# GRU steps: fewer waits ahead of the low parts on VectorE, and another order of two groups of gate products on TensorE

## What was changed

On VectorE the wait for NEW_HIGH ahead of NEW_LOW goes, and the wait for SUM_HIGH ahead of SUM_LOW; the wait on the instruction behind each of them stays (its semaphore new_ready is now called both_new). On TensorE the candidate's NEW_HIGH products move behind the reset gate's KEPT_LOW products, so that these, with their wait, come directly behind the reset gate's NEW_HIGH products.

```diff
--- before.py
+++ after.py
@@ -417,7 +417,7 @@
         r_summed, n_summed, z_summed = s.sem("r_summed"), s.sem("n_summed"), s.sem("z_summed")
         reset_ready, keep_ready, tn_ready = s.sem("reset_ready"), s.sem("keep_ready"), s.sem("tn_ready")
         renew_ready, rn_ready, cand_ready = s.sem("renew_ready"), s.sem("rn_ready"), s.sem("cand_ready")
-        kept_ready, new_ready = s.sem("kept_ready"), s.sem("new_ready")
+        kept_ready, both_new = s.sem("kept_ready"), s.sem("both_new")
 
         def two(x):
             return x.rearrange("p (k b) -> p k b", k=2)
@@ -491,14 +491,12 @@
                     dve.wait_ge(renew_ready, t + 1)
                     dve.wait_ge(tn_ready, t + 1)
                     dve.tensor_tensor(hp[:, 1 - b, NEW_HIGH, :], renew[:, b, :], tn[:, b, :], ALU.mult).then_inc(new_high, 1)
-                    dve.tensor_tensor(new[:, b, :], renew[:, b, :], tn[:, b, :], ALU.mult).then_inc(new_ready, 1)
-                    dve.wait_ge(new_high, t + 2)
-                    dve.wait_ge(new_ready, t + 1)
+                    dve.tensor_tensor(new[:, b, :], renew[:, b, :], tn[:, b, :], ALU.mult).then_inc(both_new, 1)
+                    dve.wait_ge(both_new, t + 1)
                     dve.tensor_tensor(hp[:, 1 - b, NEW_LOW, :], new[:, b, :], hp[:, 1 - b, NEW_HIGH, :], ALU.subtract).then_inc(new_low, 1)
                     dve.wait_ge(kept_ready, t + 1)
                     dve.tensor_tensor(hp[:, 1 - b, SUM_HIGH, :], new[:, b, :], kept[:, b, :], ALU.add).then_inc(sum_high, 1)
                     dve.tensor_tensor(state[:, t + 1, :, :], two(new[:, b, :]), two(kept[:, b, :]), ALU.add).then_inc(h_ready, 1)
-                    dve.wait_ge(sum_high, t + 2)
                     dve.wait_ge(h_ready, t + 2)
                     dve.tensor_tensor(two(hp[:, 1 - b, SUM_LOW, :]), state[:, t + 1, :, :], two(hp[:, 1 - b, SUM_HIGH, :]), ALU.subtract).then_inc(sum_low, 1)
                     dve.tensor_tensor(held[:, 1 - b, :], new[:, b, :], kept[:, b, :], ALU.add).then_inc(held_ready, 1)
@@ -533,9 +531,9 @@
                     gate(ps_n, 2, b, KEPT_HIGH)
                     pe.wait_ge(new_high, t + 1)
                     gate(ps_r, 1, b, NEW_HIGH)
-                    gate(ps_n, 2, b, NEW_HIGH)
                     pe.wait_ge(kept_low, t + 1)
                     gate(ps_r, 1, b, KEPT_LOW)
+                    gate(ps_n, 2, b, NEW_HIGH)
                     pe.wait_ge(new_low, t + 1)
                     gate(ps_r, 1, b, NEW_LOW).then_inc(r_summed, 1)
                     gate(ps_n, 2, b, KEPT_LOW)
```

## The computation

```python
def step(h, xz):                       # 196 steps, h is 16 x 192
    h_zrn = h @ Wh.T + bh
    x_z, x_r, x_n = jnp.split(xz, 3, axis=-1)
    h_z, h_r, h_n = jnp.split(h_zrn, 3, axis=-1)
    z = jax.nn.sigmoid(x_z + h_z)
    r = jax.nn.sigmoid(x_r + h_r)
    ncand = jnp.tanh(x_n + r * h_n)
    h_new = (1.0 - z) * ncand + z * h
    return (h_new, h_new)
```

## Where the time went without the edit

| | us |
|---|---|
| median of 3 runs (lowest, highest) | 1788.25 (1785.23, 1801.72) |
| span of the profiled execution | 1796.6 |
| first and last KEPT_LOW of the 196 steps (L570) start at | 105.5 and 524.7 |
| TensorE (PE) busy from 300 to 400 us | 83.59 |
| VectorE (DVE) busy from 300 to 400 us | 79.94 |
| ScalarE (ACT) busy from 300 to 400 us | 37.61 |
| GpSimd (POOL) busy from 300 to 400 us | 23.07 |
| granted TensorE clock from 300 to 400 us | 0.50 |

### Profiler output for the unedited kernel

The page is one execution under the profiler, slowest core; times in us unless marked ns, Lnnn a source line. Parts: engine busy times, 40 slices in busy tenths (PEclk is TensorE's granted clock), DMA queues, the critical chain, the costliest instruction groups (busy, mean ns, idle before and its releaser), DMA issues. The chain is left out here.

```text
span 1796.6 us, 51708 instructions
## 1 busy us (share of the span) xinstructions
PE 1485.9 (83%) x19315; PEld 1272.1 (71%) x19315; DVE 1269.7 (71%) x4444; ACT 973.4 (54%) x1990; POOL 855.0 (48%) x1080
## 2 busy tenths in 40 slices
PE   4868888888876888889977999899998697888978
PEld 4757777777765776767755667678774586777766
DVE  7877787877778567879956684544446646888974
ACT  3633333333344567889924234555543556888972
POOL 2712222222235056879952111456551416787984
PEclk9955555555558889999986589899995798999998
DMA  3000000000002596667215204322225468666712
GB/s 87 1 20 4 4 5 4 4 4 4 4 3 83 171 257 151 147 156 161 58 48 173 98 24 151 125 81 86 83 73 153 144 159 254 166 147 150 146 29 58
DMA packets 72178, 165.21 MB, mean 92 GB/s; under 512 B 17938, under 2 KB 43162, under 8 KB 69436
## 3 DMA queue, kind: packets, MB, share of 16 engines
q1 hardware_dynamic: 66556, 149.05, 31.3%
q0 software_dynamic: 5376, 12.85, 2.3%
HBM read 93.84 MB, written 67.42 MB: 90 GB/s over the span
## 5 line engine op out<-in xcount | busy, mean ns | idle before, releaser
L1080 POOL TENSOR_TENSOR l_arena<-l_arena,l_arena 98x784 fp32r<-98x784 f32 x192 | 358.4, 1872 | 91.3 <-ACT l_arena L1328 79.0
L514 PE MATMUL gru_ps_r<-gru_hp,gru_wp 128*128 128x16 f16 x3920 | 200.1, 176 | 68.1 <-DVE gru_hp L489 68.1
L514 PEld LDWEIGHTS gru_ps_r<-gru_hp,gru_wp 128*128 128x128 f16 x3920 | 150.8, 106 | 88.5 <-DVE gru_hp L489 88.5
L567 POOL TENSOR_TENSOR gru_kept<-gru_keep,l0s_state 128x32 f32<-128x32 f32 x196 | 49.3, 251 | 305.4 <-ACT gru_keep L582 305.4
L1388 DVE TENSOR_REDUCE l_ps<-l_ps 98x4 f32<-98x784 f32 x192 | 187.5, 977 | 9.1 <-PE l_ps L1159 3.2
L514 PE MATMUL gru_ps_n<-gru_hp,gru_wp 128*128 128x16 f16 x3920 | 191.1, 174 | 0.0
L1197 PE MATMUL l_ps<-l_arena,l_arena 128*66 128x196 f32 x768 | 162.1, 264 | 20.9 <-POOL l_arena L1080 20.1
L580 ACT ACTIVATE gru_reset<-gru_ps_r,gru_unscale 128x32 f32<-128x32 f32 x196 | 56.4, 288 | 216.8 <-PE gru_ps_r L514 216.8
L1325 ACT ACTIVATE l_arena<-l_ps 98x784 fp32r<-98x784 f32 x192 | 158.4, 825 | 4.6
L1328 ACT ACTIVATE l_arena<-l_ps 98x784 f32<-98x784 f32 x192 | 157.0, 818 | 0.0
L1198 PE MATMUL l_ps<-l_arena,l_arena 128*66 128x196 f32 x768 | 155.0, 255 | 0.0
(11 more groups left out here) (389 smaller groups left out, 4568.9 us busy)
## 6 DMA issues: line engine op xcount, KB each, us to landing
l_arena<-qk SPq DMA_DIRECT2D x96, 294.0 KB
qk<-l_arena SPq DMA_DIRECT2D x48, 392.0 KB, 9.0
rel<-l_arena SPq DMA_DIRECT2D x24, 686.0 KB
l_arena<-rel SPq DMA_DIRECT2D x48, 343.0 KB
qk<-l_arena SPq DMA_DIRECT2D x12, 784.0 KB, 7.9
l_arena<-in_experts_dram SPq DMA_DIRECT2D x8, 1152.0 KB, 7.6
l_arena<-x SPq DMA_DIRECT2D x24, 294.0 KB, 5.3
l_arena<-x SPq DMA_DIRECT2D x24, 196.0 KB, 3.1
```

The costliest lines, as they stand in the source:

```text
L514: last = pe.matmul(out[:, b, B * m:B * m + B], wp[:, wi, g, m, :], hp[:, b, part, B * k:B * k + B], start=False, stop=True, skip_group_che ...
L1080: pool.tensor_tensor(pl[g % LOWS][:TH, :, :], p32[:TH, g % 2, :, :], ph[:TH, g % 4, :, :].bitcast(f32), ALU.subtract).then_inc(pl_ready, 1)
```

## Timing with the edit

New time over old: 1.0075, so slower.

| | before | after |
|---|---|---|
| median of 5 runs (lowest, highest), us | 1788.25 (1785.23, 1801.72) | 1805.14 (1801.47, 1806.12) |
| span of the profiled execution, us | 1796.6 | 1804.3 |
| first and last KEPT_LOW of the steps start at, us | 105.5, 524.7 | 104.6, 532.9 |
| a usual GRU step, us | 2.150 | 2.187 |
| steps over 2.4 us | 0 of 195 | 6 of 195 |

The changed kernel is slower: the ratio of its time to the time before is 1.0075, 95% interval 1.0043 to 1.0108 (the two medians alone give 1.0094). In the profiles the steps take 9.1 us more from first to last (428.3 against 419.2 us, start to start of the kept product), and the layers behind them take the same time. The step lengths in the table are distances between starts of GpSimd's kept product. A usual step of the kernel before is the mean of two lengths, 2.147 and 2.153 us, between which its steps alternate.

The account below looks back on a forecast made before the run. The prediction took TensorE as pacer of each GRU step, in a loop of L489, 50 matmuls and the update-gate sigmoid. 1788 + 4 (new stall) - 0 (VectorE's waits) = 1792 us, range 1781 to 1804.

Parts of the forecast that it names:

- the sum of 4 us: Over the 196 GRU steps: a new TensorE stall of 0.02 us each adds 4 us, VectorE's removed waits save 0.
- the loop of L489, 50 products and the update-gate sigmoid: In each GRU step: L489, 50 small matmuls, sigmoid, L489 set the time; only what lengthens or shortens this loop counts.
- The new stop at the kept low part: TensorE in each GRU step: wants GpSimd's kept low part at 402.43, gets it at 402.45; 0.02 us, 4 us in all.
- VectorE's two waits bring nothing: Ahead of NEW_LOW and SUM_LOW: NEW_LOW's chain starts hundredths of a microsecond earlier, but TensorE never visibly waits for it; counted 0.
- the new-low products hide nothing: TensorE's new-low products had no visible wait before, so the six matmuls now ahead of them hide nothing; counted 0.
- the forecast's way to a faster end: An unlisted 0.03 us stall on the new low part, removed by the earlier VectorE chain, gives 1782 us; no own chance.
- The rival of 1808 us: TensorE sees the kept low part 0.1 us later than wanted, 20 us over 196 steps; slower by over 1%: 0.10.

## Review

### Why the prediction was right in kind and too small in size

The forecast was 1792 us, about no change, within 1781 to 1804. The median came out at 1805.14 us, 1.1 us above the range; the ratio of 1.0075 times the old median is 1801.7 us, inside it. The change is small and it is a loss. That the result lies near the upper edge has two reasons that the sum of 4 us didn't hold: the stop that it priced was larger, and a second cost wasn't in it.

**The main cause.** TensorE now wants the reset gate's kept low part 0.16 us earlier in each of the 196 GRU steps. GpSimd ends it only 0.02 us before TensorE's weight load could start, and the load starts 0.05 us behind that end, 0.03 us late. A usual step grew from 2.150 to 2.187 us, 7.2 us over the steps, of the 9.1 us that the steps grew in the trace (419.2 to 428.3 us). The new order alone, with VectorE's waits as before, gave a usual step of 2.187 us and 426.4 us for the steps. The old order with the fewer waits gave 2.147 us a step. The changed kernel with only GpSimd's low part made 0.07 us sooner, by the order of its two waits, gave 2.147 us as well, in TensorE's new order. So it is the late operand and neither the order as such nor VectorE.

**That the loop of L489, 50 products and the update-gate sigmoid sets the step: not the tightest loop.** L489 is VectorE's product that makes the kept high part, the first operand of the next step, and its wait was the only one of TensorE that the forecast took from the list. TensorE has a second one, too short for the list of waits. In the kernel before:

```profile
401.40 0.25 DVE L484 SCALAR_TENSOR_TENSOR gru_cand<-gru_rn,gru_unscale,l_arena 128x32 f32<-128x32 f32 x1
401.66 0.19 DVE L489 TENSOR_TENSOR gru_hp<-gru_keep,gru_shares 128x32 f16<-128x32 f32 x1
401.69 0.23 ACT L584 ACTIVATE gru_n<-gru_cand 128x32 f32<-128x32 f32 x1
...
402.06 0.24 PEld L514 LDWEIGHTS gru_ps_n<-gru_hp,gru_wp 128*128 128x128 f16 x6
```

From these six loads to the next block at 402.26 it is 0.20 us, and from that block of six to the next at 402.43 only 0.17. In between TensorE waits 0.04 us for the new high part, which L493 makes from the tanh. In the single records L493 starts 102 ns after the tanh's end and the load 53 ns after L493's end (medians, the same in both kernels), so nothing is free in that chain. The tightest loop is new-high products, reset sigmoid, reset product, candidate's addition (L484), tanh, L493; the forecast's loop has 0.04 us to spare. This did the sum no harm, as the new stop lies in both loops, between the new-high products and the reset gate's sum, and went into the step whole. It matters for the second cost below: a halt of VectorE on the reset product makes L489 0.22 us late but L493 0.31 us, and the step grows by 0.31 us.

**The new stop at the kept low part: right in place and kind, too small.** It was sized at 0.02 us a step, 4 us in all, from GpSimd's end, 0.05 us to TensorE, and the moment at which TensorE wants it. It measured 0.03 us at the weight load and 0.033 us on the products behind it. A part of the difference is rounding: the stop is a difference of three readings in hundredths of a microsecond. The step that the forecast read has, to the nanosecond, GpSimd's end at 402.406 us, the wanted load at 402.427 us and, by the medians, 52 ns from end to load: 31 ns and not 20. The other part is that the steps before alternate between 2.147 and 2.153 us, and the stop is 33 ns against the longer and 39 against the shorter ones. In the mean the last product of a step starts 1619 ns after L489 before and 1655 ns after the change: 36 ns, which is the growth of the usual step. With GpSimd's two waits exchanged in the changed kernel the stop was gone and the steps took 421.1 in place of 428.3 us, 7.2 us less. (The kept-low products were the second last of the reset gate's and candidate's six groups ahead of the reset gate's sum, not the third last as the forecast says; third last is where they are now. The sum used the right places.)

**VectorE's two waits bring nothing: right for the usual step, wrong in the sum.** The gap ahead of each low part fell from 0.10 to 0.03 us, the chain behind got 0.14 us shorter, and nothing waited for it. The Trainium skill, Perfetto Trace Analysis, section Identifying Dependency Chains, states that an instruction which waits on several engines may get separate semaphore-wait instructions ahead of it. The trace agrees, and has such an instruction also where both waits are for VectorE's own results: the two removed waits are two records fewer in each step, 14 for 16.

What the forecast had at zero was 2 us. At each 128th of its records VectorE can halt, by up to 0.35 us. With 16 records a step this always fell behind the start of the candidate's addition and was over before that had ended; with 14 the place walks, and falls on the critical chain in six of the 196 steps. The fewer waits alone gave these six steps, the order alone gave none, and two memsets ahead of the steps in the otherwise old kernel moved the halts onto the reset product in each eighth step and made the steps 7.8 us longer (419.2 to 427.0 us).

**That the new-low products hide nothing: right.** They start without a gap in both kernels: with NEW_LOW ready at 955 ns they started at 1062 ns before; after, ready at 885 ns, they start at 1095 ns. So the forecast's way to a faster end, a stop of 0.03 us there that the shorter VectorE chain takes away, didn't exist.

**The rival of 1808 us: near the median by chance.** It held that TensorE sees the kept low part 0.1 us later than it wants it. The lateness is 0.03 us.

**What stays open.** The steps account for 0.5% of the 0.75% (0.43 to 1.08%), which the interval allows. But the run with the fewer waits alone (steps longer by 1.7 us, 0.1%) came out at 1.0036 (1.0015 to 1.0057), and the one with two memsets ahead (7.8 us, 0.43%) at 1.0074 (1.0047 to 1.0101), so what their steps explain lies just below their intervals. The old program timed against itself gave 1.0006 (0.9987 to 1.0026). The profiles can't decide it, as the other layers' part went from 1264.0 to 1275.3 us in the seven of them with the same code there. Whether 3 to 5 us of the loss lie outside the steps isn't settled. Nor is it known why the old steps alternate between two lengths.

### What to carry to other kernels

Before an operand's use is moved forward on a pacing engine, set its arrival (here the producer's end and 0.05 us) against the start of the weight load that wants it, in nanoseconds and for several steps: once the slack of a few hundredths of a microsecond is gone, each step loses what is missing. A list of waits leaves out stops of 0.04 us, which a loop of 196 steps repeats 196 times; compare the distances of blocks of the same length to find them. Where an instruction has two waits, write first the one that ends last, so that the separate wait instruction is over early; here that brought an operand forward by 0.07 us for nothing. In a loop of many short unrolled steps, compare the lengths of the single steps, as rare long ones are invisible in means and in a look at one step, and they depend on how many instructions the engine ran ahead of and in each step.

### What the runs showed of the hardware

VectorE can halt by itself at each 128th instruction record, waits included. On the reset product the distance from the wait ahead of it grows from 102 to 417 ns, 0.31 us; on L493 from 66 to 418 ns. At other places it is 0.1 to 0.16 us or can't be seen. Where it falls behind an instruction that still runs (the wait ahead of L489, behind the candidate's addition) the step isn't longer.

The halts go with the instruction stream. In the kernel before, behind each of the 25 places in the steps a packet of 8192 bytes starts in an instruction queue, 0.65 to 0.98 us after the start of the late record. The page of the profile counts the packets, before:

```profile
q8 instruction: 158, 2.59, 0.6%
q14 instruction: 88, 0.72, 0.1%
```

and after:

```profile
q8 instruction: 158, 2.59, 0.6%
q14 instruction: 85, 0.70, 0.1%
```

VectorE has 392 records fewer after the change, three blocks of 128, and queue 14 has three packets fewer. Queue 8 moves 16384 bytes a packet, and its 158 packets go with TensorE's 40475 records, 256 to a packet. The Trainium skill, Runtime: NRT & Kernel Launch, section Instruction fetch mechanics, states that each engine's instruction memory is refilled in blocks of 256 instructions, and that the cost of crossing one is mostly hidden. For TensorE the counts agree; for VectorE the distance here is 128 and the cost is not hidden where it falls on the chain, and the measurement decides. That VectorE stands still because it waits for such a packet isn't shown: the packet that the trace has there starts behind the late record.

TensorE's start on an operand from another engine is 52 to 53 ns behind the producer's recorded end (GpSimd's kept low part, VectorE's new high part; weight load of 128x128 fp16, granted clock 0.50). Behind such a stop the first product starts 5 ns after its weight load and the second 48 ns after the first; in a train a load runs 25 ns ahead of its product and products start 27 ns apart. The stop read at the load (31 ns) is the one that the products behind it keep (32 to 33 ns).
